# Storing and loading the split keys ahead of the split queries in the first stage of an audio tower

### What does this kernel compute?

```
h = L0_tok(x)                      # conv over 7 positions, 192x192 mix, relu, max pool by 2, FFT, layer norm
h = h + L0_attn(layernorm(h))      # 12 heads of 16 features, 375 positions
h = h + L0_ffn(layernorm(h))       # 16 experts, each takes its best tokens, and a shared part
h = h + L1_attn(layernorm(h))      # attention over the 16 items
h = h + L1_ffn(layernorm(h))       # 8 experts

# L0_attn
qkv = (x @ qkv_w.T).reshape(B, N, 3, H, D).transpose(2, 0, 3, 1, 4)
q, k, v = qkv[0], qkv[1], qkv[2]
attn = softmax(einsum('bhnd,bhmd->bhnm', q, k) * scale + pos_bias)
out = einsum('bhnm,bhmd->bnhd', attn, v).reshape(B, N, C) @ proj_w.T + proj_b
```

### What does the change do?

Four things are changed.

1. The parts are paired in another order. The six products are the same; now places 0 to 2 hold query parts 0, 1, 2, places 3 and 4 parts 0, 1, and place 5 part 0, all neighbours in DRAM.
2. The scratch in DRAM and the tile `qkp` are laid out by half, then by part, so that several query parts can be loaded by one DMA: 3 parts to 48 partitions, 2 to 32, 1 to 16.
3. SP stores the keys as soon as both key halves are split, loads them, and only then stores and loads the queries. Keys and queries have a semaphore each for their store (`out_k`, `out_q`).
4. `PLACE` moves 28 jobs by a slot or more. The split jobs were `q0`, `k0`, `q1`, `k1` in slots 17, 19, 21, 23; now `k0` is in slot 17, `q0` and `k1` in slot 19, `q1` in slot 23. Since banks follow the order, some jobs change their bank.

```diff
-Q_PART, K_PART = (0, 0, 1, 0, 2, 1), (0, 1, 0, 2, 0, 1)
+Q_PART, K_PART = (0, 1, 2, 0, 1, 0), (0, 0, 0, 1, 1, 2)
+Q_RUNS = ((0, 3), (3, 2), (5, 1))
...
-    "xt1": -20, "hb": -6, "q0": -19, "k0": -17, "q1": -15, "k1": -13, "v0": -16, "v1": -9, "v2": -6,
+    "xt1": -21, "hb": -7, "q0": -17, "k0": -19, "q1": -13, "k1": -17, "v0": -15, "v1": -10, "v2": -6,
...
-SPLIT = ["q0", "k0", "q1", "k1"]
+SPLIT = ["k0", "k1", "q0", "q1"]
...
-                    for n in range(2):
-                        sp.wait_ge(part3_done, len(SPLIT) * b + 3 + n)
-                        sp.dma_start(d["qk"][n].rearrange("t (f c) s -> c (t f) s", c=DH), qkp[:, n].rearrange("c t f s -> c (t f) s")).then_inc(out_qk, 16)
-                    sp.wait_ge(out_qk, 32 * b + 32)
-                    for place, parts in enumerate(zip(Q_PART, K_PART)):
-                        for n, (dst, part) in enumerate(zip((qst, kst), parts)):
-                            sp.dma_start(dst[place * HD:(place + 1) * HD, par].rearrange("e (f h) s -> e f (h s)", f=2),
-                                         d["qk"][n, part].rearrange("(f e h) s -> e f (h s)", f=2, e=HD)).then_inc(ld_qk, 16)
+                    sp.wait_ge(part3_done, len(SPLIT) * b + 2)
+                    sp.dma_start(d["qk"][1].rearrange("f t c s -> c (f t) s"), qkp[:, 1].rearrange("c f t s -> c (f t) s")).then_inc(out_k, 16)
+                    sp.wait_ge(out_k, 16 * b + 16)
+                    for place, part in enumerate(K_PART):
+                        sp.dma_start(kst[place * HD:(place + 1) * HD, par].rearrange("e (f h) s -> e f (h s)", f=2),
+                                     d["qk"][1, :, part].rearrange("f (e h) s -> e f (h s)", e=HD)).then_inc(ld_qk, 16)
+                    sp.wait_ge(part3_done, len(SPLIT) * b + 4)
+                    sp.dma_start(d["qk"][0].rearrange("f t c s -> c (f t) s"), qkp[:, 0].rearrange("c f t s -> c (f t) s")).then_inc(out_q, 16)
+                    sp.wait_ge(out_q, 16 * b + 16)
+                    for at, many in Q_RUNS:
+                        sp.dma_start(qst[at * HD:(at + many) * HD, par].rearrange("e (f h) s -> e f (h s)", f=2),
+                                     d["qk"][0, :, 0:many].rearrange("f t (e h) s -> (t e) f (h s)", e=HD)).then_inc(ld_qk, 16)
...
-                    pe.wait_ge(ld_qk, 16 * 2 * len(Q_PART) * (b + 1))
+                    pe.wait_ge(ld_qk, 16 * (len(K_PART) + len(Q_RUNS)) * (b + 1))
...
-                if m == 0:
-                    ge(act, out_qk, 32 * b)
+                if name == "q0":
+                    ge(act, out_q, 16 * b)
+                if name == "k0":
+                    ge(act, out_k, 16 * b)
```

More of the change, by code:

```diff
@@ L194, in phase1 @@
         xnT = sb("xnT", [DH, 2, S])
-        qkp = sb("qkp", [DH, 2, PARTS, 2, S], BF16)
+        qkp = sb("qkp", [DH, 2, 2, PARTS, S], BF16)
         rest = sb("rest", [TT, 3, S])
@@ L235, in phase1 @@
         part1_done, part2_done, part3_done = (sem(n) for n in ("part1_done", "part2_done", "part3_done"))
-        out_qk, ld_qk = sem("out_qk"), sem("ld_qk")
+        out_q, out_k, ld_qk = sem("out_q"), sem("out_k"), sem("ld_qk")
         tap0_done, conv_done, relu_done = sem("tap0_done"), sem("conv_done"), sem("relu_done")
@@ L280, in split_places @@
             left = rest[:, SPLIT.index(name) % 3, :]
-            return *(qkp[:, "qk".index(kind), c, n, :] for c in range(PARTS)), left[0:DH, 0:S]
+            return *(qkp[:, "qk".index(kind), n, c, :] for c in range(PARTS)), left[0:DH, 0:S]
         def head(u):
@@ L486, in job @@
                 elif kind in ("q", "k"):
-                    if name == "q0":
+                    if name == SPLIT[0]:
                         pe.wait_ge(done["xt0"], b + 1)
@@ L2132, in lay_out @@
     return d
-_SCRATCH = [("qk", (2, PARTS, D, S), BF16), ("st", (EXP, B, S), F32), ("x1", (B, SP, XROW), F32), ("h3", (B, SP, D), F32),
+_SCRATCH = [("qk", (2, 2, PARTS, DH, S), BF16), ("st", (EXP, B, S), F32), ("x1", (B, SP, XROW), F32), ("h3", (B, SP, D), F32),
             ("xs", ((XS_SPARE + 1) * 128, ROW), F32), ("lst", (EXP, SLOTS), I32)]
```

### What does the profiler show before the change?

How to read it: one execution, slowest core, us unless ns; L and a number is a source line. 1 busy time by engine, 2 the same in 40 slices (tenths; PEclk the granted TensorE clock), 3 DMA queues, 4 the chain that set the end, 5 groups by cost and what they waited for, 6 DMA issues and landing times. The chain is left out here.

```text
span 3039.3 us, 58371 instructions
## 1 busy us (share of the span) xinstructions
PE 2490.6 (82%) x18212; PEld 1845.7 (61%) x18213; DVE 1496.3 (49%) x5080; ACT 1208.8 (40%) x3215; POOL 948.2 (31%) x1135
## 2 busy tenths in 40 slices
PE   3689888989898889513599999998688778858998
PEld 1466666666666667413366665565366666648998
DVE  3667766667676775368122222222255665541211
ACT  1566666666676667205111111110144444421111
POOL 1111111111111111007354544553456665531222
PEclk8799999999999999756799999999788997869999
DMA  3333333222222222000233323334100000016664
GB/s 102 64 50 58 58 54 63 54 53 51 52 52 52 52 44 44 26 0 1 66 78 72 76 53 76 79 76 118 20 14 29 29 28 28 28 50 173 171 173 129
DMA packets 137014, 189.42 MB, mean 62 GB/s; under 512 B 48733, under 2 KB 108982, under 8 KB 136513
## 3 DMA queue, kind: packets, MB, share of 16 engines
q1 hardware_dynamic: 79909, 146.42, 20.8%
q0 software_dynamic: 54848, 33.49, 5.8%
q10 hardware_dynamic: 2008, 6.53, 0.6%
HBM read 137.03 MB, written 49.93 MB: 62 GB/s over the span
## 5 line engine op out<-in xcount | busy, mean ns | idle before, releaser
L543 ACT ACTIVATE prob<-added,nmax 125x375 f32<-125x375 f32 x576 | 350.7, 609 | 104.1 <-DVE nmax L659 79.3
L551 ACT COPY pT<-psT 125x375 f32<-125x375 f32 x576 | 266.6, 463 | 184.5 <-PE psT L426 182.9
L1281 ACT ACTIVATE sg_sb<-psS 128x375 f32<-128x375 f32 x192 | 92.9, 484 | 595.7 <-PE psT L1244 595.7
L426 PE MATMUL psT<-ident,prob 125*125 125x125 f32 x1728 | 306.4, 287 | 14.2 <-ACT pT L551 14.1
L426 PEld LDWEIGHTS psT<-ident,prob 125*125 125x125 f32 x1728 | 259.7, 192 | 74.8 <-issue 42.4
L659 DVE CUSTOM_DVE_ANT_0 added<-psS,rel 125x375 f32<-125x375 f32 x384 | 209.5, 546 | 144.6 <-issue 125.1
L1304 DVE TENSOR_TENSOR hid<-sg_sb,psT 128x375 f32<-128x375 f32 x192 | 104.9, 546 | 345.3 <-ACT sg_sb L1281 345.3
L682 DVE SCALAR_TENSOR_TENSOR conv<-xin,wdw,conv 96x750 f32<-96x750 f32 x192 | 196.8, 1025 | 27.9 <-ACT conv L557 25.5
L418 PE MATMUL psS<-kst,qst 96*125 96x375 bf16 x384 | 129.0, 336 | 88.6 <-DMA kst<-qk_dram 54.1
L1191 POOL DMA_INDIRECT h_dram<-yo,idx x96 | 191.9, 1999 | 28.2 <-issue 28.2
L1256 PE MATMUL psM<-wd_sb,hid 128*125 128x192 f32 x1152 | 191.5, 328 | 0.0
(11 more groups left out here) (309 smaller groups left out, 5584.4 us busy)
## 6 DMA issues: line engine op xcount, KB each, us to landing
wi<-in_wi_dram SPq DMA_DIRECT2D x56, 576.0 KB, 4.7
qk_dram<-qkp SPq DMA_DIRECT2D x32, 421.9 KB, 3.7
qst<-qk_dram SPq DMA_DIRECT2D x96, 140.6 KB, 7.2
kst<-qk_dram SPq DMA_DIRECT2D x96, 140.6 KB, 7.8
xr<-xs_dram SPq DMA_DIRECT2D x56, 194.0 KB, 4.1
wd_sb<-in_wd_dram SPq DMA_DIRECT2D x16, 576.0 KB, 6.9
xin<-in_x_dram SPq DMA_DIRECT2D x16, 567.0 KB, 9.6
wg_sb<-in_wg_dram SPq DMA_DIRECT2D x16, 384.0 KB, 3.8
```

The source lines that it names most:

```text
L426: mm = pe.transpose(psT[0:TT, u % 2, kt * 128:kt * 128 + TT], prob[:, u % RING, kt * TT:(kt + 1) * TT], ident[0:TT, 0:TT])
L543: act.activation(prob[:, u % RING, :], added[:, u % 3, :], ACT.Exp, bias=nmax[:, u % 3:u % 3 + 1], scale=-1.0, accum_out=psum_row[:, u:u + ...
L551: act.copy(pT[:, u % PT_RING], turned_bank(u)).then_inc(pt_done, 1)
```

### How long did it take before?

| | |
|---|---|
| time, median of 3 runs (range) | 3052.11 us (3047.14 to 3062.07) |
| the profiled execution: its own time, its span | 3041.07 us, 3039.3 us |
| mean granted clock of PE over the span | 0.909 |
| PE busy | 2490.6 us (82%) |
| PE weight loads busy | 1845.7 us (61%) |
| DVE busy | 1496.3 us (49%) |
| ACT busy | 1208.8 us (40%) |
| POOL busy | 948.2 us (31%) |

### What was expected?

PE was taken to bound the attention rounds, so its standing still is what counts; six terms sum to 75.8 us saved, from a median of 3052.11 to 2976 us, range 2948 to 3022.

### What happened to the run time?

The edit saved 2.6% of the run time.

The changed kernel takes 2967.88 us (median of 4 runs, 2960.93 to 2989.57), the kernel before 3053.21 us beside it. The ratio is 0.9738, with a 95% interval of 0.9698 to 0.9777: 2.6% faster, about 80 us (the two medians are 85 us apart). The forecast was 2976 us in a range of 2948 to 3022.

What follows compares the result with a forecast made beforehand.

Steps and rivals of the forecast that it cites:

- term 5: Inside the rounds: moved side jobs shorten PE's waits, net 5 us saved, bounds -13 and +21.
- Steps (a) to (e): Round 5, from key splits through stores and loads: all data landed at 521.5, 3.4 us before PE runs out.
- Term 1: Between rounds: the nine gaps that the loads end all go, 30.5 us saved, bounds 25 and 30.5.
- Term 2: Gap before round 1: 1.8 us of it left, 4.2 us saved, bounds 3.4 to 6.0.
- a clock that falls without a gap: Sign named beforehand: if PE's granted clock falls with no gap ahead of it, the prediction is wrong.
- Term 3: Five gaps at the loop's jump, 24.7 us: 12.0 left, 12.7 saved, bounds 0 and 24.7.
- Rival A: At the loop's jump: it stays as dear because engines fetch instructions again; 55.9 us saved, 2996 us, chance 0.13.
- rival B: At the loop's jump: it is hidden altogether and PE starts at once; 2957 us, chance 0.10.
- Term 4: Round starts: with gaps gone the granted clock stays up, 23.4 us saved, bounds 12 and 32.
- C: Between rounds: queries still land late, the store waiting behind key loads; half of each gap stays, 3016 us, chance 0.12.
- D: Stores and loads: they only change places on one queue, last landing stays at 527.9; 3052 us, chance 0.03.
- E: Round's edge: DVE becomes late through the last tap, 6 us a round, slower at 3060 us, chance 0.05.

Runs made afterwards that it cites:

- keys_late: The changed kernel with its six key loads issued behind both stores, wide query loads kept: 2967.75 us, 0.9754 of the kernel before.
- narrow_q: The changed kernel with six query loads of 16 partitions instead of three wide ones, keys still first: 2966.71 us, 0.9747 of the kernel before.
- old_loads: The changed kernel with twelve loads of 16 partitions, six key then six query parts, all behind both stores: 2989.45 us, 0.9837 of the kernel before.
- late_query: The changed kernel with the query store issued only after the round's score 32 of 36: 3059.51 us, 1.0067 of the kernel before.
- old_loads_alt: The changed kernel with twelve loads of 16 partitions behind both stores, query and key part by turns: 3034.37 us, 0.9982 of the kernel before.
- after_again: The changed kernel, unchanged, run again in the last group of runs: 2967.57 us, 0.9761 of the kernel before.
- before_unrolled: The kernel before with its loop of twelve rounds written out, nothing else changed: 3019.97 us, 0.9928 of the kernel before.
- unrolled: The changed kernel with its loop of rounds 2 to 13 written out: 2928.66 us, 0.9649 of the kernel before.
- side_only: The kernel before with the new job places except for the four splits and `v0`: 3031.79 us, 0.9960 of the kernel before.
- split_only: The changed kernel with the old places for all jobs except the four splits: 2987.93 us, 0.9826 of the kernel before.

### Why was the prediction right, point by point?

The sum against the two profiled executions (3041.07 and 2960.93 us; 80.2 us of span). The terms are rounded so that the sum closes; by the table above term 5 is 16.5.

```
term                                   predicted   measured
1 nine gaps at edges without jump           30.5       30.5
2 gap before round 1                         4.2       -1.5  (gap of 6.0 gone, round 0 longer by 1.5)
3 five gaps at the jump                     12.7       11.6
4 the lower clock at the starts             23.4       17.2  (rounds 1 to 14 16.9, round 15 0.3)
5 side jobs                                  5.0       16.4  (the rest of rounds 1 to 14)
6 the start                                  0.0        1.7
later stages                                 0.0        4.3
sum                                         75.8       80.2
```

- **Steps (a) to (e), the transfers.** Right within a us or so. The key store landed after 3.6 us (3.7 taken), the key loads in 8.3 us (9.2), the query store 5.4 us after its issue (5.8), the query loads in 7.5 us (7.5), and the margin was 4.2 us (3.4). Of the two reasons for the margin the prediction did not see that either suffices: `keys_late` and `narrow_q` have the same time. Nor did it see that its price of a load, 1.17 us, belonged to loads by turns: (14.7 - 3.3) / 11 = 1.04 us in `old_loads`, and 44 us hung on that order. A margin buys nothing, only its lack costs, which is why a transfer that is 0.9 us shorter than taken moved no term.
- **Term 1** came as worked out. All nine are gone, and `late_query` and `old_loads_alt` show that late data bring them back.
- **Term 2** failed in this execution. The gap went (1.8 us of it were expected to stay, none did), but round 0 had a clock of 0.71 where before it had 0.88, and it took 1.5 us longer. The window of before:

```profile
97.70:165.20 67.50, 50.46 (x393) 36.84 (x393) 43.28 (x158) 44.49 (x130) 10.17 (x11) 0.88 0.32 54
```

  In `after_again` it was 5.0 us shorter, which is what the term says. So the term holds at most as a mean; round 0 went from 62.6 to 73.1 us over the kernels above. The prediction had named a clock that falls without a gap as a sign against it, and round 0 comes near that: 0.59 from 100 to 110 us, with PE busy for 9.0 of the 10.
- **Term 3** held: 13.1 us left where 12.0 were taken. DVE's 2.91 us at a later jump was a good stand-in for PE. What went was in the main the wait for the loads: at these five edges of the kernel before they landed 3.0 to 3.8 us after PE's end, 16.7 of the 24.7 us, and `before_unrolled`, which has no jump, still waits 15.7 us there. How much of the 8 us behind the landings was queueing stays open. Rival A (24.7 us stay) and rival B (none stay) are both out by this row. `unrolled` shows it from the other side.
- **Term 4** was too large by 6.2 us. The five starts after a jump fell by 6.4 us (7.2 taken), though not by half each: one of them stayed at 6.0, three at 4.6 to 4.9 and one went to 3.1. The eight others of rounds 2 to 14 fell by 8.2 where 11.9 were taken: they run at clock 1.00, as expected, but take 3.5 us and not the 3.1 of round 11, whose gap let ACT get ahead. In round 5 PE's transposes begin at 433.58, right behind ACT's copy of `pT`, which ends at 433.53; in `keys_late` this copy ends 0.8 us before the first score, and the start takes 3.06. (PE's waits for `pT` in the row above, 29 where there were 14 of this kind, are not of these starts alone: they are 28 to 31 in `late_query` and `side_only` too, which have gaps.) Round 15's start gave almost nothing, since few matmuls stand in it.
- **Term 5** was the step mis-sized most: 16.4 us where 5 were taken (within its bound of 21). The rest is the same to within 1.6 us whatever the gaps, so it is not the clock's. I had counted 10 of the 20.9 us of `y` and `rest`, and set 5 us of losses against them that did not come. The rows gave 12.6 us for those two waits, and `split_only` shows that the many small shifts together are worth 27 us against the old table under the new splits. No row of before could tell this; a run could.
- Rivals C, D and E: no gap stayed at odd rounds (C), the landing moved from 527.9 to 4.2 us ahead of PE's end (D), and no wait inside the rounds grew by more than 9 us in total (E).

The sum was 4.4 us short of the 80.2: terms 2, 3 and 4 missed by 13 us on one side, terms 5, 6 and the later stages by 17 on the other. That it came so close is in part luck. The other 4 of the forecast's 8 us are between medians and profiled executions.

On the rule of the Trainium skill (SBUF — State Buffer, Door 1: The DMA port swizzle) that a DMA's rate hangs on the SBUF ports its partitions reach: the trace agrees in part. 843.7 KB of queries took 7.1 us in three loads (48, 32 and 16 partitions) and 8.2 us in six loads of 16, means of 14 rounds from the store's landing. The narrow loads of the kernel before, at some 123 GB/s, ran faster than the 104 GB/s given there; the measurement decides. What no part of the prediction had asked is which loads run side by side: by that section's picture two DMAs on the same 16 partitions share the same few ports, and `old_loads_alt` against `old_loads` (16.2 and 14.7 us for the same twelve) is what that would look like. The runs show the effect of the order; that the ports are its cause is only argued.

On the other rule (Runtime: NRT & Kernel Launch, Instruction fetch mechanics), a branch to code no longer held waits for its fetch: the trace agrees, with 2.4 to 2.8 us on PE at each of five jumps, with instructions loaded in that time, and with no such gap where the loop is written out.

### What carries over to other kernels?

Look for what lands last before the bound engine runs out, and bring it just ahead of that; a further us of margin is worth nothing, while each us of gap behind it cost here 1.3 to 1.9 us (`old_loads` against the changed kernel 20.3 us for 14.9 of gaps, `old_loads_alt` against `old_loads` 40.0 for 20.7), as the gap and as a longer start of the round; gaps under 1 us cost nothing in `keys_late`. When such a wait is long, ask for the order of the transfers as well as their size: not to alternate two loads on the same partitions was worth 44 us by itself. Last, a loop's jump that stands on the bound engine's path has a price that no margin of data hides: written out, the loop gives about another 1%.

### What did the runs show of the hardware that I had not expected?

- Twelve loads of 140.6 KB, each into 16 partitions, took 16.2 us when two by turns went to the same partitions and 14.7 us when six and six did.
- Gaps at the edges without a jump of 0.2 to 2.3 us (`old_loads`) left the start at 3.1 to 3.2 us in all but one of eight rounds, the one after a gap of 2.1 us; after 2.8 to 3.7 us (`old_loads_alt`) it was 5.6 to 6.0 us in seven of eight. A gap of 3.1 us left it at 3.1 in round 11 of the kernel before and of `old_loads_alt`. After jumps of 2.4 to 2.8 us it was anything from 3.1 to 6.0. So the same gap has different prices, and a price has to be counted over all rounds.
- A float32 matmul of 375 columns stands as two passes of 0.33 us in the records (twenty in 6.46 us).
- The written-out loop did not stall on its fetch: PE has no gap before any round from round 2 on, though twelve rounds of code stand in its list where two stood.
